# One over the late deviation on GpSimd, exponential and logarithm from one table, late TensorE work moved back

**Trace summary.** One profiled execution on the slowest core, in us unless ns is written; L12 is line 12 of the kernel. 1 busy time (PEld: TensorE's weight loads), 2 busy tenths in 40 slices (PEclk: granted clock), 3 DMA queues, 4 the chain that ended last, 5 costly groups with the idle time before them and its releaser, 6 DMA issues.

```text
span 740.0 us, 17485 instructions
## 1 busy us (share of the span) xinstructions
PE 656.4 (89%) x6605; PEld 505.7 (68%) x6675; DVE 581.1 (79%) x1320; ACT 579.0 (78%) x853; POOL 365.7 (49%) x534
## 2 busy tenths in 40 slices
PE   2999999999999999999977799997979797999661
PEld 1556666666665666666644798997979797999651
DVE  5566758888879888898876999858469999989672
ACT  4898888788787787887858797983669999898171
POOL 4200088888887888878868839990000000000030
PEclk9999999999999999999999899998999999899957
DMA  9996737785976959769714323311321323240030
GB/s 174 212 225 124 162 80 138 169 201 111 210 166 136 213 108 197 155 128 209 170 50 129 95 73 109 114 36 44 92 66 51 105 75 94 73 134 2 15 61 17
DMA packets 60513, 87.38 MB, mean 118 GB/s; under 512 B 7714, under 2 KB 33326, under 8 KB 60428
## 3 DMA queue, kind: packets, MB, share of 16 engines
q0 software_dynamic: 27328, 42.14, 32.1%
q1 hardware_dynamic: 33100, 44.10, 19.0%
HBM read 108.12 MB, written 21.04 MB: 175 GB/s over the span
## 4 chain that ended last, share of the span: by engine, by line
PE 47%; DVE 25%; ACT 12%; POOL 8%; issue 6%; DMA 0%; POOLq 0%; DVEq 0%; ACTq 0%
PE psS L1057 15%; DVE acc L1458 6%; PE psA L1028 5%; POOL G L704 5%; PE psR L1038 5%; PE psR L1247 4%; PE psA L1247 3%; PE psC L1247 3%; DVE x_split L1705 3%; ACT x_split L874 2%; ACT adj_in L874 2%; PE psC L1072 2%; PE psC L1076 2%; ACT at_home L786 2%; POOL G L712 2%
## 5 line engine op out<-in xcount | busy, mean ns | idle before, releaser
L704 POOL DMA_INDIRECT G<-in_x_dram,idx x160 | 183.2, 1145 | 58.4 <-DVE idx L1548 28.4
L1057 PE MATMUL psS<-hot,x_split 128*128 128x512 bf16 x698 | 196.2, 385 | 7.6 <-DVE shift L1659 2.5
L1458 DVE TENSOR_TENSOR acc<-acc,psS 128x1024 f32<-128x1024 f32 x120 | 146.0, 1217 | 69.5 <-PE psS L1057 66.6
L786 ACT ACTIVATE at_home<-psA 128x1024 fp8e4<-128x1024 bf16 x128 | 133.0, 1039 | 53.4 <-PE psA L1028 52.5
L793 ACT ACTIVATE hot<-psR,is_none 128x512 bf16<-128x512 f32 x256 | 166.0, 701 | 6.1 <-PE psR L1038 4.8
L1057 PEld LDWEIGHTS psS<-hot,x_split 128*128 128x128 bf16 x768 | 73.7, 98 | 67.6 <-DVE acc L1458 3.4
L739 POOL DMA_INDIRECT adj_in<-in_adj_dram,exact_idx x4 | 5.1, 1284 | 204.1 <-DVE exact_idx L1992 203.2
L1072 PEld LDWEIGHTS psC<-taken_book,hot 128*128 128x128 bf16 x1024 | 61.0, 97 | 60.7 <-issue 8.9
L1038 PE MATMUL psR<-at_home,first 128*128 128x512 fp8e4 x256 | 98.2, 384 | 3.4 <-ACT hot L793 3.3
L712 POOL DMA_INDIRECT G<-in_x_dram,idx_extra x80 | 90.6, 1132 | 15.1 <-POOL G L696 10.9
L1028 PE MATMUL psA<-ident_bf,adj_in 128*128 128x128 bf16 x1024 | 79.4, 221 | 14.0 <-DVE taken_book L1433 10.4
(11 more groups left out here) (316 smaller groups left out, 1209.6 us busy)
## 6 DMA issues: line engine op xcount, KB each, us to landing
adj_in<-in_adj_dram POOLq DMA_DIRECT2D x28, 1024.0 KB
adjT_dram<-at_home SPq DMA_DIRECT2D x32, 512.0 KB, 3.9
at_home<-adjT_dram SPq DMA_DIRECT2D x32, 384.0 KB, 3.6
adj_in<-in_adj_dram POOLq DMA_DIRECT2D x8, 512.0 KB, 8.3
at_home<-adjT_dram SPq DMA_DIRECT2D x16, 256.0 KB, 2.9
G<-in_x_dram,idx POOLq DMA_INDIRECT x160
own<-in_x_dram SPq DMA_DIRECT2D x8, 256.0 KB
x_dram<-x1w SPq DMA_DIRECT2D x8, 256.0 KB, 3.3
```

What stands on the lines that cost most here:

```text
L704: pool.indirect_dma_start(out=G[:, SLOT_AT[n], :], out_offset=None, in_=x, in_offset=bass.IndirectOffsetOnAxis(ap=idx[:, t, k:k + 1], axis=0),
L786: nc.scalar.copy(at[:, 2 * u:2 * u + 2, :], turn_home, saturate=True).then_inc(at_ready, 1)
L1057: mm = nc.tensor.matmul(psS[:, b, s % 2 * ROWS:(s % 2 + 1) * ROWS], x_split[:, k, s, :], hot[:, n % 4, :], start=(k == 0), stop=(k == 2))
L1458: V.tensor_tensor(acc_flat, acc_flat, psS[:, b, :], ALU.max).then_inc(free[b], 1)
```

**Starting point.**

| what | value |
|---|---|
| median of 3 runs | 741.63 us (741.19 to 742.03) |
| the profiled execution | 741.82 us, span 740.0 us |
| TensorE busy | 656.4 us (89%) |
| VectorE busy | 581.1 us (79%) |
| ScalarE busy | 579.0 us (78%) |
| GpSimd busy | 365.7 us (49%), 0.00 from 530 to 695 us |
| mean granted TensorE clock | 0.959 |
| ScalarE table loads that start from 550 to 685 us | 24, 1.28 us each |
| L923, root for the second normalisation | 8 times, 0.205 us |
| last gather of the last group lands | about 501.8 us |
| TensorE's longest wait for VectorE's `extra_max` (L1093) | 4.8 us |

**Computes.**

```python
def _layernorm(x, axis=-1, eps=1e-05):
    m = jnp.mean(x, axis=axis, keepdims=True)
    v = jnp.var(x, axis=axis, keepdims=True)
    return (x - m) / jnp.sqrt(v + eps)

# x is 4096 x 128 f32, adj 4096 x 4096 int32 with about 1 in 256 set
# L0: elementwise maximum of x over a row's neighbours (0 if it has none)
x = _layernorm(x + _L0_gnn_ref(x, adj), axis=-1)
# L1: graph attention
h = x @ W
e = leaky_relu((h @ a_src)[:, None] + (h @ a_dst)[None, :], 0.2)
valid = (adj > 0) & (h.sum(axis=1) != 0)[None, :]
att = where(valid, softmax(where(valid, e, NEG), axis=1), 0)
attention = where(att >= 1e-4, att, 0) * valid.sum(axis=1)[:, None]   # 0 where the row's top <= 1e-4
x = _layernorm(x + elu(h + attention @ h), axis=-1)
```

**Patch.** The roots of the second normalisation for groups 0 to 6 leave ScalarE: GpSimd makes one over the deviation from the variance by an integer first guess and three Newton steps, 15 instructions on 128x4 elements, each waiting for the one before where it reads it, and VectorE's reciprocal there goes. ScalarE gets explicit loads of the table that holds exponential and logarithm. The spreads of groups 0 and 1 go into one buffer fill; TensorE's last "route", "index", "turns" and "heads" come one step later, the spread of group 4 comes before the range (whose steps come later) and waits for the heads' copy, not for the range; `ENDS[0]` is 22 and not 23; the copy of `ws_rep` moves to group 1, and in the last group the normalisation of group 5 comes after the last best values.

```diff
-ENDS = [23, 26, 29, 32, 35, 38, 43, 49]
+ENDS = [22, 26, 29, 32, 35, 38, 43, 49]
+ROOT_BITS = 1597463007.0
+ROOT_STEPS = 3
-EARLY = [("shift", 7, 0), ("spread", 10, 0), ("spread", 12, 1)]
+EARLY = [("shift", 7, 0), ("spread", 10, 0)]
+SPREAD_IN = {0: 0, 1: 0, 2: 2, 3: 3}
@@ GpSimd, behind the gathers
+            def one_over_deviation(g):
+                pool.wait_ge(var1_ready, g + 1)
+                if g:
+                    pool.wait_ge(out_ready, g)
+                root.mark(nc.gpsimd.tensor_scalar(minus_half[:, :], mv[:, :, 1], -0.5, None, ALU.mult))
+                a = root.mark(nc.gpsimd.tensor_scalar(root_term[:, :], mv[:, :, 1].bitcast(I32), -0.5, ROOT_BITS,
+                                                      ALU.mult, ALU.add))
+                root.after(a)
+                root.mark(nc.gpsimd.tensor_copy(rstd[:, :].bitcast(I32), root_term[:, :]))
+                for k in range(ROOT_STEPS):
+                    root.after(root.n)
+                    a = root.mark(nc.gpsimd.tensor_tensor(root_term[:, :], rstd[:, :], rstd[:, :], ALU.mult))
+                    root.after(a)
+                    a = root.mark(nc.gpsimd.tensor_tensor(root_term[:, :], root_term[:, :], minus_half[:, :], ALU.mult))
+                    root.after(a)
+                    a = root.mark(nc.gpsimd.tensor_scalar(root_term[:, :], root_term[:, :], 1.5, None, ALU.add))
+                    root.after(a)
+                    a = root.mark(nc.gpsimd.tensor_tensor(rstd[:, :], rstd[:, :], root_term[:, :], ALU.mult))
+                root.after(a)
+                pool.sem_inc(std1_ready, 1)
+            for g in range(GROUPS - 1):
+                one_over_deviation(g)
@@ ScalarE
                     if g == GROUPS - 1 and u == 11:
+                        nc.scalar.preload_act_table_set(EXP_LN)
                         act.wait_ge(shift_ready, 1)
                         scales(0)
                         spread_rho(0)
-                    if g == GROUPS - 1 and u == 13:
                         spread_rho(1)
...
+            nc.scalar.preload_act_table_set(EXP_LN)
...
                 if i == 9:
                     deviation(GROUPS - 2)
+                    nc.scalar.preload_act_table_set(EXP_LN)
...
                 if i == 18:
                     deviation(GROUPS - 1)
+                    nc.scalar.preload_act_table_set(EXP_LN)
...
-                    if g >= BEGUN and i == AT[g, 0] - (1 if g == BEGUN else 3):
+                    if g >= BEGUN and i == AT[g, 0] - (2 if g == BEGUN else 3):
                         spread_rho(g)
...
-                    if i == NORM[g] - 1 and g < GROUPS - 1:
-                        deviation1(g)
@@ TensorE
                     if g == BEGUN:
-                        wait_taken(pe, "range", 0)
+                        wait_taken(pe, "heads", GROUPS + 2)
...
-                if i == 4:
+                if i == 5:
                     late("route", GROUPS)
...
-                if i == 13:
+                if i == 14:
                     late("route", GROUPS + 1)
-                if i == 14:
+                if i == 15:
                     late("index", GROUPS + 1)
-                if i == 16:
+                if i == 17:
                     late("turns", GROUPS + 2)
-                if i == 17:
+                if i == 18:
                     heads(GROUPS - 1)
                 if i == 19:
+                    spread_s(BEGUN)
+                if i == 21:
                     find_range()
-                if i == 20:
-                    spread_s(BEGUN)
@@ VectorE
-                        if u == 15 and g >= 2:
+                        if u == 15 and 2 <= g < GROUPS - 1:
                             normalise(g - 2)
...
             mask_piece(0, 2)
+            normalise(GROUPS - 3)
+            join(GROUPS - 1)
...
                 dve.wait_ge(std1_ready, g + 1)
-                a = mark(V.reciprocal(rstd[:, :], std[:, :]))
-                after(a)
+                if g == GROUPS - 1:
+                    a = mark(V.reciprocal(rstd[:, :], std[:, :]))
+                    after(a)
...
                 if i == 14:
                     scale_part(4)
+                if i == 15:
                     extra_rows(GROUPS - 1)
...
-                if i == 19:
+                if i == 21:
                     scale_part(5)
                     ranges()
-                if i == 22:
+                if i == 23:
                     take_ranges()
                     row_columns()
```

More of the change, by code:

```diff
@@ L40 @@
 SEGS_DONE = [sum(PARTS[k][1] - PARTS[k][0] for g, k in ORDER[:i + 1]) for i in range(len(ORDER))]
-ENDS = [23, 26, 29, 32, 35, 38, 43, 49]
+ENDS = [22, 26, 29, 32, 35, 38, 43, 49]
 STEPS_AFTER = 7
+EXP_LN, SQRT = "natural_log_exp_and_others", "sqrt_and_others"
 NORM = [min(ENDS[g] + 4, ENDS[g + 1] + 1) for g in range(GROUPS - 1)] + [ENDS[-1] + 3]
@@ L239, in build @@
         std = sb("std", [P, GT])
+        minus_half = sb("minus_half", [P, GT])
+        root_term = sb("root_term", [P, GT])
         rstd = sb("rstd", [P, GT])
@@ L409, in build @@
         std1_ready = sem("std1_ready")
+        root_step = sem("root_step")
         out_ready = sem("out_ready")
@@ L734, in _ @@
                         gather(g - 1, n)
+            root = Tally(pool, root_step)
+            def one_over_deviation(g):
[20 more added lines that the diff above has]
+                one_over_deviation(g)
             pool.wait_ge(ex_listed, 1)
@@ L822, in save_heads @@
                 save.then_inc(free[b], 1)
+            act.wait_ge(consts_dve, 1)
+            nc.scalar.activation(std[:, 0:1], ones[:, 0:1], ACT.Relu)
             split(0, 0)
@@ L843, in spread_rho @@
                 if g < BEGUN:
-                    b = wait_fill(act, ("spread", g, 0))
-                    from_ps, done = regions(("spread", g, 0))[0], free[b]
+                    fill = ("spread", SPREAD_IN[g], 0)
+                    b = wait_fill(act, fill)
+                    from_ps, done = regions(fill)[g - SPREAD_IN[g]], free[b]
                 else:
@@ L849, in spread_rho @@
                     from_ps, done = psS[:, 0, 0:ROWS], rho_ready
-                nc.scalar.activation(rho[g % 4], from_ps, ACT.Exp, bias=cols[:, 3:4], scale=1.0 - ALPHA).then_inc(done, 1)
+                spread = nc.scalar.activation(rho[g % 4], from_ps, ACT.Exp, bias=cols[:, 3:4], scale=1.0 - ALPHA)
+                if g:
+                    spread.then_inc(done, 1)
             def relu_segs(i, a, b):
@@ L867, in relu_segs @@
                         if g < BEGUN:
-                            wait_taken(act, "spread", g)
+                            wait_taken(act, "spread", SPREAD_IN[g])
                         else:
@@ L975, in _ @@
             deviation1(GROUPS - 1)
+            nc.scalar.preload_act_table_set(EXP_LN)
             act.wait_ge(ex_neg_ready, 1)
             nc.scalar.activation(e4[:, 0, :], e4[:, 0, :], ACT.Exp, bias=zero1[:, :]).then_inc(ex_uexp_ready, 1)
+            nc.scalar.preload_act_table_set(SQRT)
             act.wait_ge(ex_var_ready, 1)
@@ L1164, in spread_s @@
             def spread_s(g):
+                if g == 0:
+                    b = claim(("spread", g, 0))
+                    pe.wait_ge(w_aug_ready, 1)
+                    for k in range(2):
+                        mm = nc.tensor.matmul(regions(("spread", g, 0))[k], ws_rep[:, :], x1T[:, k * ROWS:(k + 1) * ROWS],
+                                              start=True, stop=True)
+                    mm.then_inc(filled[b], 1)
+                    return
                 if g < BEGUN:
                     b = claim(("spread", g, 0))
-                    if g == 0:
-                        pe.wait_ge(w_aug_ready, 1)
                     to_ps, done = regions(("spread", g, 0))[0], filled[b]
@@ L1219, in _ @@
                         spread_s(0)
-                    if g == GROUPS - 1 and u == 12:
-                        spread_s(1)
             def starts(g, t):
@@ L1723, in _ @@
                             top_keys(g - 1, (u + 1) // 2)
+                        if g == GROUPS - 1 and u == 6:
+                            wait_taken(dve, "heads", GROUPS - 1)
+                            limit(DCOL, slice(0, SHIFT_SEGS))
                         if u in (4, 6) and g >= 2:
@@ L1727, in _ @@
                             decode(g - 1, u - 6)
+                        if g == GROUPS - 1 and u == 8:
+                            take_shift()
                         if u in (8, 9):
@@ L1747, in _ @@
                             mask_piece(0, u - 14)
-                        if u == 15 and g >= 2:
+                        if u == 15 and 2 <= g < GROUPS - 1:
                             normalise(g - 2)
[L1750 to L1760, removed]
+                    if g == 1 and u == 14:
+                        V.tensor_copy(ws_rep[:, :], w_aug[:, SCOL:SCOL + 1].to_broadcast([P, P])).then_inc(w_aug_ready, 1)
+                    if g == GROUPS - 1 and u in (12, 13):
```

(5 more changed lines are left out.)

**Outcome.** The kernel now needs 1.3% less time.

| what | before | after |
|---|---|---|
| median | 741.41 us (738.87 to 742.03, 4 runs) | 731.33 us (730.11 to 732.42, 4 runs) |
| ratio, 95% interval | | 0.9874 [0.9847, 0.9901] |
| a second set of runs | 739.70 us | 731.98 us, 0.9902 [0.9870, 0.9935] |
| span of the profiled execution | 740.0 us | 728.6 us |
| last copy of the first phase (`codes`) | 407.17 us | 399.47 us |

The changed kernel is faster, by 7 to 9 us if each ratio is laid on 740 us. The milestones say where to look: 7.7 us are there at the end of the first phase, 11.7 us at the copy of `x1T`, and 10.3 us at the last sums. Behind that copy the changed kernel gained nothing more.

What follows compares the result with a forecast made beforehand. It took waiting chains to bound until about 550 us, ScalarE and VectorE to 630, then TensorE. Terms of about 4, 1.28, 1, 2.5 and 1.4 us made about 10 us by 630; 8 arriving gave 733.6 us, range 728.0 to 739.5.

Steps and rivals of the forecast that it cites:

- its 8 us: Whole kernel: what the prediction took to arrive at the end of the gains it listed, giving 733.6 us.
- the late chains: Until about 550 us: chains from the last gather leave all engines waiting, ScalarE 10.53 us and 4.08 us.
- the 1.28 us: ScalarE, ahead of the last scales: a table load of 1.28 us leaves the chain from the last gather.
- About 4 us: Spread of group 4, until about 550 us: it no longer waits for the range, a gain of about 4 us.
- 1 us for one more part during the gather: TensorE awaiting the last gather: one more part fills idle time, heads still follow by the same latency, only 1 us counted.
- 2.5 us and 1.4 us: 550 to 630 us: VectorE's idle share gives 2.5 us over 80, seven reciprocals with their waits 1.4 more.
- The 3.9 us of the sum: 550 to 630 us: the 2.5 us of VectorE's idle share and the 1.4 us of the reciprocals, taken together.
- 12.2 us between the variance and the reader, so 0.81 us for each: GpSimd's chain, 559.85 to 572.07: 15 instructions may take 0.81 us each before VectorE is held.
- The case named for a slower kernel: GpSimd instructions take about 1.0 us; VectorE stands some 3 us in seven groups, about 748 us; chance of slower 0.07.
- The last regime gives nothing except some clock.: From 630 us on: TensorE is full, 30.00 of 30, so it is the limit and yields only some clock.

Runs made afterwards that it cites:

- the first experiment: Kernel before with only the changes to the last group of the first phase: 735.47 us against 740.12, ratio 0.9931 [0.9902, 0.9959].

**Why the prediction had the size right and the places wrong.**

The forecast was 733.6 us, 728.0 to 739.5, and the kernel took 731.33 us, 0.9874 [0.9847, 0.9901] of the kernel before, and 0.9902 [0.9870, 0.9935] in a second set of runs. The number held; the sum behind it did not. It put its 8 us into the removed waits and table loads of the second phase, and the measured gain has two other sources. That the time came near is luck: gains of 5.1 and 4.7 us that the sum did not name stand against a loss of 3.5 to 5.5 us that it did not count.

**The main cause.** The gain comes from two effects, both ahead of the copy of `x1T` at 522.49 us in the kernel before, each run by itself. First, the reordering of the first phase's last group: in the kernel before, with only this edit, the time was 735.47 against 740.12 us, 0.9931 [0.9902, 0.9959], 5.1 us of 740. Second, one table load taken early on ScalarE, behind group 6's root at about 458 us instead of at 473 us: added to that kernel alone it gave 729.21 us, 0.9868 [0.9850, 0.9885], 4.7 us more; with all the other explicit loads but not this one the time was 734.50 us, 0.9945 [0.9927, 0.9962]. It works through GpSimd: VectorE's masks then wait for ScalarE here and there, 0.18 us between two of them, and the longest hold of a gather beside them falls from 7.12 to 3.45 us. The 30 gathers of the last group start within 58.58 us and not 62.96 us, and TensorE, which had to wait 4.92 us for VectorE's maxima of these rows, waits 0.21 us. The reordering and all the explicit loads, with the roots and the placement as before, came to 0.9838 [0.9804, 0.9873], which is more than the whole change gives.

**What was said of the first phase: nothing.** The sum began at the late chains. This is the first step that failed, by leaving out. The diff moved work in the last group of the first phase, and the rows of that stretch would have priced it: four table loads of 1.28 us from 385 to 399 us became two, and a wait of VectorE for TensorE's selected rows, 3.09 us behind the late taking of the shift, went. 5.1 us were missing there. How they divide among the edits was not measured.

**What was said of the gathers: nothing.** Of the explicit loads early in the second phase the sum had only the 1.28 us that one takes off ScalarE's chain ahead of the last scales. The load that mattered did so by what it set off two engines away, 4.4 us on the gathers and 4.7 us on TensorE's wait for them. The prediction did not ask why one gather took 7.11 us in the kernel before where others took 1.00 us.

**"About 4 us" for the spread of group 4 no longer waiting for the range, and 1 us for one more part during the gather.** The waits did go (ScalarE's 4.08 us and the 10.53 us before it), the time did not follow. With the placement put back the changed kernel took 730.99 us, 0.9889 [0.9857, 0.9922], between the two ratios of the whole change. The one more part was to fill TensorE's wait for the last gathered rows, 4.80 us in the kernel before; with the early table load this wait is 0.20 us under the old placement too, so there was nothing left to fill. What the placement gives without that load, no run shows. The reasoning took a wait on one engine for time on the path. From the copy of `x1T` on, which was 11.7 us ahead of before, the last heads' scales were only 4.9 us ahead (524.82 against 529.67), since two masks of the part that now stands there go first, and TensorE waited 5.88 us for them. And the masks of the part that was pulled forward run against the last gathers, 1 to 2.3 us on the 58.58.

**"2.5 us and 1.4 us" from over 25 us of table loads in the middle.** The bound was sound in kind: VectorE is what is full there, so little comes of an idler ScalarE. But it came to nothing: from the sums of group 2 to those of group 5 the kernel took 56.34 us before and 56.66 after, with VectorE at 54.58 and 54.22 us. VectorE's idle time there is not all ScalarE's doing, and the new wait for GpSimd took what was left. With the Newton steps left out, so that nothing waits for GpSimd, the same stretch took 55.59 us, and the whole way from `x1T` to the last sums 166.5 us against 171.1 with the roots on ScalarE and all the table loads: about 4.7 us is what 23 loads, with the reciprocals, are worth when all goes well. The 3.9 us of the sum were near that, for a kernel without the chain.

**"12.2 us between the variance and the reader, so 0.81 us for each" of GpSimd's 15 instructions.** The slack was measured rightly and the danger named, but the forecast took it that the chain fits. This step failed: an instruction takes 0.20 us when VectorE is quiet and up to 3.4 us while it masks, since it is through only when the mask that runs has ended, and in group 0 the chain took 12.3 us from 541.51 to 553.84, where VectorE, had it not had to wait, would have come to it at 550.81, 9.4 us after the variance and not 12.2. VectorE waited 10.4 us in all, three times 3.03 us and three times 0.45. The case named for a slower kernel, some 3 us in each of seven groups, happened in three groups. Put back on ScalarE, the roots made the changed kernel faster: 726.74 us, 0.9827 [0.9797, 0.9858], 3.5 to 5.5 us less; with the placement also as before the chain costs 3.8 us (0.9838 against 0.9889). The root on GpSimd, the first thing that the title names, is the part that loses.

**"The last regime gives nothing except some clock."** Here it gave something back: from the sums of group 5 to the last ones 55.39 us before, 57.01 after, with TensorE busy for 53.55 us of it and the waits for GpSimd beside it; 53.32 us without the Newton steps. TensorE had been full over 30 us from 630 on before, and not over the whole stretch.

So the parts, by ratios laid on 740 us: the first phase's order −5.1 us, the explicit loads −6.9 us (of which the one load −4.7), the late placement −0.8 us, which is none within the intervals, the root on GpSimd +3.5 to +5.5 us; in sum −7.3 to −9.3 us. That this is the two measured results is no test, since each part is the step from one measured kernel to the next; in another order the parts that work on the same wait, the one load and the placement, may come out otherwise.

What stays open: how the 5.1 us divide; the 2.2 us between the one load alone and all of the loads (0.9868 against 0.9838), which is within the intervals, though in the traces the way from the copy of `x1T` to the last sums is 171.4 us with the other loads and 172.9 us without them; why a gather stands through six masks in one place and through one in another; and some 2 us of scatter that are there by 154 us in executions of one and the same kernel (the first root at 152.48 or 154.40 us in two of the changed kernel).

**What to carry to other kernels.**

An idle engine is not a free one: before work is moved to GpSimd, its instruction must be priced beside what VectorE does at that time, and the chain's length against the shortest gap between producer and reader, not the gap in the kernel before. Look in the profile for one instruction that takes several times what its equals take (a gather of 7.12 us among those of 1.00): it names a contention, and a small delay at the right place may be worth more than the work removed. Two parts that aim at the same wait do not add up. A change of several parts is to be priced part by part, the side parts of the diff too; here the order of the first phase, a side part, and one table load won, and the root on GpSimd lost.

**What the runs showed of the hardware that was not expected.**

- GpSimd's instructions do not slow down by a factor beside VectorE's two-input operations, they are held until the operation that runs has ended: a 128x4 multiplication took 0.20, 2.12 and 3.19 us, the cast 2.88 us in the mean of seven, and each of the 20 long ones of the changed kernel ended 0.04 to 0.08 us behind a mask's end. No gap between masks was needed: from 542.11 us three instructions got through behind three masks in a row.
- The issue of an indirect DMA is held as well, but less evenly: 1.00 us free; 1.89 us for many that were issued 0.2 us into a mask, the one at 461.26 us in the kernel of the first experiment for instance, though the next mask followed at once; 3.45 us behind three masks in a row, and 7.12 us behind six (6.9 us of masks). An issue that fell into a gap of 0.18 us took 1.01 us.
- A delay helped: a table load of 1.28 us put in front of ScalarE's weights 16 us earlier than it had been, none added and none taken away, made the kernel 4.7 us faster. The Trainium skill, in "ScalarE: Activation LUTs", section What ACT_TABLE_LOAD costs, gives about 1283 ns for a load; the trace has 1283 ns in the mean too. It adds some 1380 ns of draining to each switch; behind the load at 457.67 the next instruction starts at 458.96, with nothing between, so here the measurement decides.
- The Trainium skill, in "ScalarE: Activation LUTs", section "Table sets: the hidden batching unit", says that one set holds both exponential and logarithm. The runs show that this saved loads only together with the root's going: with the root back on ScalarE, and the explicit loads kept, 23 loads ran from 550 to 685 us, as many as in the kernel of the first experiment, which has no explicit load, and 24 before.
